# Two-hop graph network on one core: the layers of blocks 0 to 6 as three split products, the steps around them placed by tables

## The edit

For blocks 0 to 6 each layer product becomes three fp32r matmuls: the weights are split once at the end of turn 0, ScalarE writes a high part of the hidden values (and, for the inner layers, the full values as a second pass), and VectorE subtracts to get the low part. Block 7 keeps its fp32 layers. `rowsum`, `hid_hi` and `hid_lo` lie in space of other tiles, and there are seven raw slots in place of eight. The places of the steps come from tables: in a turn the layers move from h = 1, 3, 5 to 1, 6, 11, the degree from 8 to 13, the merge from 14 to 18, with the steps of ScalarE and VectorE placed to match. Block 7's sums are read out before the first new split of sweep 2 instead of after three of them; its other steps keep their places.

```diff
-RAW_SLOTS = 8
+RAW_SLOTS = 7
...
+TURN_PE = {"layer0": 1, "layer1": 6, "layer2": 11, "degree": 13, "merge": 18}
+TURN_ACT = {"sums": 2, "relu0": 4, "relu1": 6, "relu2": 8, "degree_sqrt": 10, "sqrt": 13}
+TURN_DVE = {"sums_low": 2, "low0": 4, "low1": 6, "bm": 8, "degree_value": 9, "degree": 10, "add": 12, "stats": 12,
+            "moments": 12, "root": 13, "norm": 13}
+LAST_PE = {"degree": 0, "layer0": 1, "layer1": 2, "layer2": 3, "merge": 4}
+LAST_ACT = {"sums": 5, "relu0": 9, "degree_sqrt": 9, "relu1": 10, "relu2": 10, "sqrt": 14}
+LAST_DVE = {"bm": 8, "degree_value": 9, "degree": 10, "add": 11, "stats": 12, "moments": 13, "invert": 14, "newton": 15,
+            "norm": 16, "high": 17, "low": 18}
...
+        rowsum = part[:, 0:BLOCK]
+        hid_hi = [hs_hi[:, (6 + br) * BLOCK:(7 + br) * BLOCK] for br in range(2)]
+        hid_lo = [hs_lo[:, (6 + br) * BLOCK:(7 + br) * BLOCK] for br in range(2)]
...
+            def split_weights():                                   # ScalarE
+                act.wait_ge(s_w, 64)
+                nc.scalar.activation(w_hi[:, :], wts[:, 0:2 * LAYERS * D], ACT.Copy).then_inc(s_w_hi, 1)
...
-                    nc.scalar.activation(hid[br][:, :], sum_bank[m % 2][br][:, :], ACT.Identity,
-                                         scale=gain[:, br:br + 1]).then_inc(s_hid, 1)
+                    nc.scalar.activation(hid_hi[br] if m < NB - 1 else hid[br][:, :], sum_bank[m % 2][br][:, :],
+                                         ACT.Identity, scale=gain[:, br:br + 1]).then_inc(s_hid, 1)
...
+                    if m < NB - 1 and l < LAYERS - 1:
+                        nc.scalar.activation(hid_hi[br], mlp_bank[br][:, :], ACT.Relu,
+                                             bias=bias[:, c:c + 1]).then_inc(s_hid, 1)
                     nc.scalar.activation(hid[br][:, :], mlp_bank[br][:, :], ACT.Relu,
                                          bias=bias[:, c:c + 1]).then_inc(s_hid, 1)
...
+            def split_weights():                                   # VectorE
+                dve.wait_ge(s_w_hi, 1)
+                nc.vector.tensor_tensor(w_lo[:, :], wts[:, 0:2 * LAYERS * D], w_hi[:, :].bitcast(F32),
+                                        ALU.subtract).then_inc(s_w_lo, 1)
+
+            def sums_low(m):
+                for br in range(2):
+                    dve.wait_ge(s_hid, m * HID_STEPS + br + 1)
+                    nc.vector.scalar_tensor_tensor(out=hid_lo[br], in0=sum_bank[m % 2][br][:, :],
+                                                   scalar=gain[:, br:br + 1], in1=hid_hi[br].bitcast(F32),
+                                                   op0=ALU.mult, op1=ALU.subtract).then_inc(s_hid_lo, 1)
+
+            def hidden_low(m, l):
+                for br in range(2):
+                    dve.wait_ge(s_hid, m * HID_STEPS + 2 + 4 * l + 2 * br + 2)
+                    nc.vector.tensor_tensor(hid_lo[br], hid[br][:, :], hid_hi[br].bitcast(F32),
+                                            ALU.subtract).then_inc(s_hid_lo, 1)
...
             def layer(m, l):
                 for br in range(2):
-                    pe.wait_ge(s_hid, m * HID_STEPS + (2 * l + br + 1))
-                    c = W_LAYER[br][l]
-                    nc.tensor.matmul(mlp_bank[br][:, :], wts[:, c:c + D], hid[br][:, :],
-                                     start=True, stop=True).then_inc(s_mlp, 1)
+                    c = slice(W_LAYER[br][l], W_LAYER[br][l] + D)
+                    pe.wait_ge(s_hid, m * HID_STEPS + (br + 1 if l == 0 else 2 + 4 * (l - 1) + 2 * br + 2))
+                    nc.tensor.matmul(mlp_bank[br][:, :], w_hi[:, c], hid_hi[br], start=True, stop=False)
+                    nc.tensor.matmul(mlp_bank[br][:, :], w_lo[:, c], hid_hi[br], start=False, stop=False)
+                    pe.wait_ge(s_hid_lo, m * HID_LO_STEPS + 2 * l + br + 1)
+                    nc.tensor.matmul(mlp_bank[br][:, :], w_hi[:, c], hid_lo[br], start=False, stop=True)\
+                      .then_inc(s_mlp, 1)
```

More of the change, by code:

```diff
@@ L56 @@
 STEP_NAMES = ("aggregate", "out", "relu", "add", "stats", "moments", "sqrt", "root", "rstd", "norm")
-LAGS = [(4, 4, 8, 10, 11, 12, 14, 15, 16, 18)] * 5 + \
-    [(4, 4, 7, 8, 9, 10, 11, 12, 12, 13), (4, 4, 6, 7, 7, 8, 8, 8, 8, 9), (1, 1, 3, 5, 6, 7, 8, 9, 10, 11)]
+LAGS = [
[8 rows of a table added]
+]
 STEP_AT = [{name: LAST[p] + lag for name, lag in zip(STEP_NAMES, LAGS[p])} for p in range(NB)]
@@ L106 @@
 WARM = 3
-HID_STEPS = 2 * (LAYERS + 1)
+HID_STEPS = 2 + 4 * (LAYERS - 1) + 2
+HID_LAST = 2 * (LAYERS + 1)
+HID_LO_STEPS = 2 * LAYERS
 MLP_STEPS = 2 * LAYERS
@@ L138, in build @@
         rowacc = sb("rowacc", [P, UNIT])
-        rowsum = sb("rowsum", [P, BLOCK])
         hid = [sb(f"hid{br}", [P, BLOCK]) for br in range(2)]
         wts = sb("wts", [P, 9 * D])
+        w_hi = sb("w_hi", [P, 2 * LAYERS * D], F32R)
+        w_lo = sb("w_lo", [P, 2 * LAYERS * D], F32R)
         bias = sb("bias", [P, 6])
@@ L174, in build @@
         s_hid = sem("hidden_ready")
+        s_hid_lo = sem("hidden_low_ready")
+        s_w_hi = sem("weights_high_ready")
+        s_w_lo = sem("weights_low_ready")
         s_mlp = sem("layer_done")
@@ L357, in _ @@
                         if v == UPB - 1:
+                            split_weights()
                             act.wait_ge(s_gain, 1)
                         continue
-                    if v == 3:
+                    if v == TURN_ACT["sums"]:
                         sums_out(g - 1)
@@ L363, in _ @@
                             save_part(g - 1)
-                    if v == 4:
+                    if v == TURN_ACT["relu0"]:
                         relus(g - 1, 0)
-                    if v == 5:
+                    if v == TURN_ACT["relu1"]:
                         relus(g - 1, 1)
-                    if v == 6:
+                    if v == TURN_ACT["relu2"]:
                         relus(g - 1, 2)
-                    if v == 9:
+                    if v == TURN_ACT["degree_sqrt"]:
                         square_root((g - 1) * 2)
-                    if v == 12:
+                    if v == TURN_ACT["sqrt"]:
                         square_root((g - 1) * 2 + 1)
@@ L378, in _ @@
                                 high2(m)
-            for m in range(PRE, STEPS2):
-                if m < N2:
+            for m in range(PRE - 1, STEPS2):
+                if PRE <= m < N2:
                     high2(m)
-                if m == PRE + 2:
+                if m == LAST_ACT["sums"]:
                     sums_out(NB - 1)
                     save_part(NB - 1)
-                if m == PRE + 3:
+                if m == LAST_ACT["relu0"]:
                     relus(NB - 1, 0)
+                if m == LAST_ACT["degree_sqrt"]:
                     square_root((NB - 1) * 2)
-                if m == PRE + 4:
+                if m == LAST_ACT["relu1"]:
                     relus(NB - 1, 1)
+                if m == LAST_ACT["relu2"]:
                     relus(NB - 1, 2)
-                if m == PRE + 8:
+                if m == LAST_ACT["sqrt"]:
                     square_root((NB - 1) * 2 + 1)
@@ L458, in accumulate @@
                     dve.wait_ge(s_acc, acc_count(k))
-                    nc.vector.tensor_tensor(rowsum[:, :], rowacc[:, 0:BLOCK], rowacc[:, BLOCK:UNIT],
+                    nc.vector.tensor_tensor(rowsum, rowacc[:, 0:BLOCK], rowacc[:, BLOCK:UNIT],
                                             ALU.add).then_inc(s_acc, 1)
@@ L563, in _ @@
                         x_low(v + 2)
+                    if g > 0 and v == TURN_DVE["sums_low"]:
+                        sums_low(g - 1)
+                    if g > 0 and v == TURN_DVE["low0"]:
+                        hidden_low(g - 1, 0)
                     for a in ROWACC_AFTER[k]:
@@ L572, in _ @@
                               .then_inc(s_gain, 1)
+                        if v == UPB - 1:
+                            split_weights()
                         continue
-                    if v == 7:
+                    if v == TURN_DVE["low1"]:
+                        hidden_low(g - 1, 1)
+                    if v == TURN_DVE["bm"]:
                         add_bm(g - 1)
-                    if v == 8:
+                    if v == TURN_DVE["degree_value"]:
                         degree_value(g - 1)
-                    if v == 9:
+                    if v == TURN_DVE["degree"]:
                         degree(g - 1)
-                    if v == 11:
+                    if v == TURN_DVE["add"]:
                         h_add(g - 1)
+                    if v == TURN_DVE["stats"]:
                         statistics(rows(g - 1), s_ln, (g - 1) * LN_STEPS)
-                    if v == 12:
+                    if v == TURN_DVE["moments"]:
                         moments(s_ln, (g - 1) * LN_STEPS)
-                    if v == 13:
+                    if v == TURN_DVE["root"]:
                         invert(rstd[0][:, :], (g - 1) * 2 + 1)
                         newton(rstd[0][:, :], s_ln, (g - 1) * 2 + 1)
```

(53 more changed lines are left out.)

## What the kernel has to compute

```python
# adj 4096x4096, x and x2 4096x128, D = 128, L = 3
def conv(x, a, eps, W, b):
    ax = a @ x
    h = ax + (1.0 + eps[0]) * ax
    for i in range(L):
        h = relu(h @ W[i].T + b[i])
    return h

out1 = conv(x, adj, eps1, W1, b1)
out2 = conv(x2, adj, eps2, W2, b2)
x = layernorm(x + concatenate((out1, out2), axis=1) @ Wm.T + bm)
d = sum(adj, axis=1) ** -0.5
x = layernorm(x + relu((d[:, None] * adj * d[None, :]) @ x @ W))
```

## The kernel as it stood

| what | value |
|---|---|
| time, median of 3 runs (lowest to highest) | 628.46 us (628.39 to 629.96) |
| the profiled execution's own time, and its span | 628.95 us, 627.2 us |
| TensorE busy (matmul) | 603.5 us, 96% |
| VectorE busy | 474.0 us, 76% |
| ScalarE busy | 284.3 us, 45% |
| chain that ended last | PE 81%, DVE 10%, issue 4%, ACT 3% |
| `mlp` matmuls (the layers) | 96 passes, 45.2 us busy |

### Its profile

The page is one execution under the profiler, slowest core; times in us unless marked ns, Lnnn a source line. Parts: engine busy times, 40 slices in busy tenths (PEclk is TensorE's granted clock), DMA queues, the critical chain, the costliest instruction groups (busy, mean ns, idle before and its releaser), DMA issues.

```text
span 627.2 us, 7427 instructions
## 1 busy us (share of the span) xinstructions
PE 603.5 (96%) x2662; PEld 479.7 (76%) x2662; DVE 474.0 (76%) x748; ACT 284.3 (45%) x380; POOL 4.7 (1%) x13
## 2 busy tenths in 40 slices
PE   8999999999999999999999999998999999999982
PEld 5787787688778877887788778885878876888761
DVE  5999889588867966786668655854477985779994
ACT  5745433532443254225322432243434557558874
POOL 0000000000000000000000000000000000000001
PEclk9999999999999999999999999999999999999997
DMA  8956644432533333333333322333256595769921
GB/s 310 386 217 236 227 176 164 164 143 105 203 128 149 143 145 134 135 134 135 136 123 127 145 109 100 127 143 129 105 202 214 202 330 184 278 256 318 329 103 67
DMA packets 32853, 112.30 MB, mean 179 GB/s; under 512 B 3952, under 2 KB 4592, under 8 KB 32816
## 3 DMA queue, kind: packets, MB, share of 16 engines
q1 hardware_dynamic: 31968, 109.73, 47.3%
q0 software_dynamic: 560, 1.84, 0.7%
q10 hardware_dynamic: 288, 0.26, 0.2%
HBM read 109.71 MB, written 2.10 MB: 178 GB/s over the span
## 4 chain that ended last, share of the span: by engine, by line
PE 81%; DVE 10%; issue 4%; ACT 3%; DMA 1%; SPq 1%; DVEq 0%; ACTq 0%
PE sum L666 19%; PE sum L668 19%; PE sum L667 19%; PE mlp L681 7%; PE ah L666 5%; PE ah L668 5%; PE ah L667 5%; DVE a_lo L439 3%; DVE x_lo L439 3%; PE mix L690 2%; DMA part<-x 1%; ACT a_hi L309 1%; DVE stats L496 1%; PE mix L673 1%; DVE rowacc L456 1%
## 5 line engine op out<-in xcount | busy, mean ns | idle before, releaser
L309 ACT ACTIVATE a_hi<-raw 128x1024 fp32r<-128x1024 f32 x161 | 169.2, 1058 | 268.7 <-PE ah L668 161.7
L439 DVE TENSOR_TENSOR a_lo<-raw,a_hi 128x1024 fp32r<-128x1024 f32 x161 | 195.7, 1222 | 120.4 <-ACT a_hi L309 119.7
L666 PE MATMUL sum<-a_hi,x_hi 128*128 128x512 f32 x512 | 210.0, 410 | 2.5 <-DVE a_lo L439 2.5
L668 PE MATMUL sum<-a_hi,x_lo 128*128 128x512 f32 x512 | 199.8, 390 | 0.0
L667 PE MATMUL sum<-a_lo,x_hi 128*128 128x512 f32 x512 | 199.4, 390 | 0.0
L456 DVE TENSOR_TENSOR rowacc<-rowacc,raw 128x1024 f32<-128x1024 f32 x120 | 146.3, 1219 | 0.1
L666 PEld LDWEIGHTS sum<-a_hi,x_hi 128*128 128x128 f32 x512 | 96.2, 188 | 28.8 <-issue 8.4
L667 PEld LDWEIGHTS sum<-a_lo,x_hi 128*128 128x128 f32 x512 | 96.3, 188 | 23.9 <-issue 5.0
L668 PEld LDWEIGHTS sum<-a_hi,x_lo 128*128 128x128 f32 x512 | 96.1, 188 | 20.7
L439 DVE TENSOR_TENSOR x_lo<-raw,x_hi 128x1024 fp32r<-128x1024 f32 x38 | 45.4, 1219 | 9.8 <-ACT x_hi L309 9.8
L666 PE MATMUL ah<-a_hi,hs_hi 128*128 128x512 f32 x132 | 51.6, 391 | 0.0
(11 more groups left out here) (73 smaller groups left out, 435.7 us busy)
## 6 DMA issues: line engine op xcount, KB each, us to landing
raw<-adj SPq DMA_DIRECT2D x199, 512.0 KB, 3.2
res<-x SPq DMA_DIRECT2D x7, 256.0 KB, 7.4
part<-x SPq DMA_DIRECT2D x7, 256.0 KB, 7.8
out<-res POOLq DMA_DIRECT2D x7, 256.0 KB, 2.3
wts<-weights SPq DMA_DIRECT2D x1, 576.0 KB, 5.0
raw<-adj SPq DMA_DIRECT2D x2, 256.0 KB, 3.7
out<-res SPq DMA_DIRECT2D x1, 256.0 KB, 2.0
res<-x ACTq DMA_DIRECT2D x1, 128.0 KB, 3.6
```

Source lines behind the costliest of these rows:

```text
L309: nc.scalar.activation(hi[:, c], slot(n), ACT.Copy).then_inc(s_hi, 1)
L439: nc.vector.tensor_tensor(lo[:, c], slot(n), hi[:, c].bitcast(F32), ALU.subtract).then_inc(s_lo, 1)
L666: nc.tensor.matmul(acc[:, :], w_hi[:, wc], hi[:, ac], start=first, stop=False)
L668: return nc.tensor.matmul(acc[:, :], w_lo[:, wc], hi[:, ac], start=False, stop=last)
```

## Expected

TensorE was taken to bound the kernel from the first turn to mid sweep 2, if ScalarE and VectorE keep ahead: 628.5 - 8.5 - 1.0 + 4.5 = 623.5 us, range 618.5 to 628.5 us.

## Timing with the edit

The kernel now needs 1.7% less time.

The changed kernel takes 617.83 us (617.74 to 619.13) against 628.78 us for the kernel before on the same chip: a ratio of 0.983, 95% interval 0.981 to 0.985, faster by 11.0 us. The profiled span falls from 627.2 to 616.1 us. The range of the prediction, 618.5 to 628.5 us, lies just above it.

What follows compares the result with a forecast made beforehand.

Steps and rivals of the forecast that it cites:

- The saving per layer: Split layers on TensorE: 0.36 us a layer, 7.6 us over 21 layers, put at 8.5 us with the data-type change gone.
- the change of data type: Around split layers on TensorE: no longer there on either side, raising the estimated saving from 7.6 to 8.5 us.
- two to three units of slack for the later merge: Turns other than turn 1 and the start of turn 2: this slack absorbs the later merge; no loss priced.
- The early read-out: Head of sweep 2: reading block 7's sums before the splits takes one 1.06 us split from TensorE's wait, about 1 us.
- The loss in turn 1: Turn 1, where VectorE has no room: h of block 0 some 2.5 us late, plus 1.5 us at turn 2's first layer.
- a late h: Turn 1: h of block 0, needed at unit 14, should come some 2.5 us late.
- the first layer of turn 2: Start of turn 2: VectorE's backlog holds up this layer, whose low part waits behind its queue, by another 1.5 us.
- Seven raw slots: Raw slots, seven in place of eight: priced as a loss of 0.5 us.
- The strongest way to the other side: Seven turns: VectorE's in-order waits for low parts cost TensorE 1.8 us each, about 631 us; chance of slower 0.09.

## Afterwards

### Why the direction was right and the size wrong

The kernel became 11.0 us faster, 628.8 to 617.8 us; 5.0 us had been forecast, to 623.5 us. Main cause of the outcome: 8.5 us less matmul time from the split layers, 4.3 us of waits taken away by the new places of the steps, 1.75 us by the early read-out of block 7's sums, less 3.55 us that block 0's split costs in turn 1, where VectorE has no room for its new work. That sums to 11.0 us. Against the forecast, 4.3 of the 6.0 us that were missed are the gain by the places, for which the sum had no term.

- **The saving per layer was right.** It was put at 8.5 us for 21 layers. Turns 2 to 6, in which TensorE has no gap in either kernel, are each 1.22 us shorter with three split layers, so 0.41 us a layer and 7 x 1.22 = 8.5 us. The figure read directly from the rows, 1.72 - 1.36 = 0.36 us, was a little low, and 0.9 us were added for the change of data type without a row for it. The timeline of the kernel before bears its size out: in turn 1 the second and third layer start 4.49 us apart, with twelve matmuls of 0.227 us between them, which leaves 1.76 us for an fp32 layer. Whether the data type is the reason was not tested. The Trainium skill, "FP8 and Floating Point Precision", section "TensorE Precision Notes", counts a true FP32 matmul as four passes; by that a layer would take six passes in place of eight and save 2 x 0.227 = 0.45 us by this trace's distance of two fp32r matmuls (an estimate), and the trace comes near it with 0.41 us.

- **What the new places take away was missing from the sum.** This is the step that failed. The prediction took TensorE to be the chain almost without a gap up to the middle of sweep 2, counted two to three units of slack for the later merge, and gave the move of the steps no gain at all. But two of TensorE's waits of the kernel before, 1.8 us before block 6's third layer and 1.3 us before its merge, were listed in the view of waits, and both come from places: TensorE arrived at a step whose input stood behind other work in a helper's order. Before the third layer that was a split of ScalarE which itself waited for a slot that TensorE had to free; before the merge it was VectorE's low parts and row sums, behind which the copy of the degree stood until 461.3 us, though its products were done at about 444 us. With the new places alone and fp32 layers the kernel took 624.6 against 629.2 us on the same chip; turn 7 fell by 3.6 us and turn 1 by 0.7 us. The Trainium skill, "PSUM — Partial Sum Buffer", section "Engine vs sequencer instructions", calls the queues of ScalarE and VectorE strict FIFO. The trace agrees: ScalarE sat idle for 4.79 us in front of a split while two relus that were ready stood behind it.

- **The early read-out was undersized.** Moving the read-out of block 7's sums ahead of the splits was priced at one split of 1.06 us. Alone it shortened turn 7 by 1.75 us, the whole wait, as the read-out moves under products that don't need the sums. The gap was there to be read: 1.88 us between two matmuls that otherwise lie 0.23 us apart.

- **The loss in turn 1 was right in kind, near in size by luck, and partly in the wrong place.** Forecast were 4.0 us: 2.5 us in turn 1, by a late h (the layernormed result) of block 0, and 1.5 us at the first layer of turn 2. Measured against 54.29 us for turn 1 with the new places and fp32 layers, less the 1.22 us of the layers, turn 1's 56.62 us is 3.55 us too long. Three waits make most of it, listed with 0.9 us at the first layer and 0.7 us at the third, each for a low part, and 1.0 us after h. Turn 2 has no wait at all, so one term was too small and the other had nothing to it. With block 0 alone left in fp32, so that VectorE gets no low parts in turn 1, all three went, turn 1 took 54.29 us and the kernel 615.8 us: in that turn the split costs 3.55 us and gives 1.22 us. That VectorE's queue is the carrier is read from the waits; the split's four extra passes of ScalarE went with it in that run and were not tested apart.

- **Seven raw slots for 0.5 us: too much, as far as was tested.** With seven slots, the new places, the early read-out and fp32 layers turn 1 took 54.30 us, against 54.29 us with eight slots; the head was at most 0.3 us longer. Split layers with eight slots were not run.

- **The strongest way to the other side,** that VectorE's in-order waits for low parts cost 1.8 us in each of seven turns, did not occur with the new places: turns 2 to 7 have none. With the former places such waits did come. Split layers there took 633.7 us, slower than the kernel before; the waits over 1 us lie in turns 1 and 7, not in all seven, and part of that loss is the clock, below. So of the two sets of places only the new one lets the split gain: 5.1 us over fp32 layers at the same places.

### What to carry to other kernels

When steps move in the order of an engine, go through the waits that the profile of the kernel before lists and ask of every wait of the bounding engine whether the move takes it away; price those as gains, not only the new waits as losses. A side step that waits behind a buffer-bound operation in an in-order queue can hold up the engine that has to free the buffer, and moving its consumer later on the bounding engine cost nothing here as long as other work was there: with the new places and fp32 layers, turns 2 to 6 kept their length within 0.01 us. And where a change pays per stage, check each stage for room on the helper engine: here the same split gives 1.2 us in six turns and loses 2.3 us in the one where VectorE was already full.

### What the runs showed of the hardware

TensorE's clock fell around its longest waits. With split layers at the former places TensorE waited 2.23 and then 2.63 us around the start of turn 1; three windows of that run, from the second wait on:

```profile
57.60:61.00 3.40, 0.70 (x3) 0.30 (x3) 3.37 (x5) 1.56 (x2) 0.00 (x0) 0.87 0.70 213
61.00:63.00 2.00, 2.00 (x5) 1.61 (x6) 2.00 (x3) 1.17 (x2) 0.00 (x0) 0.50 0.44 172
...
70.00:75.00 5.00, 5.00 (x23) 4.02 (x22) 4.46 (x6) 3.36 (x5) 0.00 (x0) 1.00 0.45 171
```

The granted clock drops to 0.50, the 1.2 GHz level. The Trainium skill, "TensorE: Matmul & The Clock Gate", section "What's actually happening", gives two levels of the clock, 1.2 and 2.4 GHz, and the trace agrees with 0.50 and 1.00. In the timeline the matmuls lie 0.43 us apart in place of 0.23 us, 12 of them from 61.59 to 66.28 us, some 2.4 us lost. The same followed two waits of 2.36 and 1.18 us in its turn 7, with a granted clock of 0.52 from 441 to 446 us.

It also fell after a single wait. In the profiled execution with block 0 left in fp32, TensorE waited for 2.39 us in the head:

```profile
11.42 0.77 PE L747 MATMUL sum<-a_hi,x_hi 128*128 128x512 f32 x1 [2.39 <-DVE a_lo L492]
11.98 0.63 PE L748 MATMUL sum<-a_lo,x_hi 128*128 128x512 f32 x1
12.41 0.63 PE L749 MATMUL sum<-a_hi,x_lo 128*128 128x512 f32 x1
```

The granted clock is 0.50 from 11.4 to 13.0 us, and the matmuls lie 0.43 us apart up to 14.54 us, some 1.4 us lost. Behind shorter waits it stayed up, even where two came close together: in the kernel before, waits of 1.8, 1.3 and 1.5 us left the clock of turn 7 at 1.00, and behind two of 1.30 and 1.65 us, which ended at 613.64 and 616.91 us, it was 1.00 from 612 to 619 us. In the run at the former places the slow clock added some 2.4 us each time, to 4.9 us of waits in one place and to 3.5 us in the other: there, taking the waits away would be worth half to two thirds more than their length.
